# Embedding gathers in two bursts, group 2 copied within SBUF, group 1's strips from split weights

**Profiler page.** How to read it: one execution, slowest core, us unless ns; L and a number is a source line. 1 busy time by engine, 2 the same in 40 slices (tenths; PEclk the granted TensorE clock), 3 DMA queues, 4 the chain that set the end, 5 groups by cost and what they waited for, 6 DMA issues and landing times.

```text
span 121.5 us, 1888 instructions; the slowest of 8 cores (112.2 to 121.5 us)
## 1 busy us (share of the span) xinstructions
PE 107.0 (88%) x578; PEld 79.0 (65%) x578; DVE 76.1 (63%) x206; ACT 58.0 (48%) x192; POOL 80.6 (66%) x78
## 2 busy tenths in 40 slices
PE   3982954999999996897599999989999999999992
PEld 2761733645474463585388888677888888887991
DVE  3005211726878999959949775968957895991010
ACT  0500130136976960678135468964658667712021
POOL 1877771000489999999999999999757959930000
PEclk9999555569999999999959999999999999999999
DMA  0671799217200022700000023799893000000000
GB/s 7 144 221 8 247 262 343 30 47 204 78 3 8 8 21 74 252 6 3 3 0 11 3 21 60 236 302 309 274 337 111 3 0 0 0 0 5 0 0 0
DMA packets 10067, 11.05 MB, mean 91 GB/s; under 512 B 4754, under 2 KB 8655, under 8 KB 9930
## 3 DMA queue, kind: packets, MB, share of 16 engines
q1 hardware_dynamic: 8982, 9.76, 27.0%
q10 hardware_dynamic: 404, 1.02, 2.9%
q0 software_dynamic: 672, 0.17, 1.4%
HBM read 10.75 MB, written 0.19 MB: 90 GB/s over the span
## 4 chain that ended last, share of the span: by engine, by line
PE 56%; DVE 15%; DMA 13%; another core or an unknown queue 5%; issue 5%; SPq 3%; ACTq 1%; ACT 0%; DVEq 0%
PE strip L866 9%; PE strip L884 8%; PE strip L880 8%; PE strip L881 8%; DVE z L554 7%; PE acc L840 6%; DMA w_mirror<-in_w_lower 5%; DVE scaled L587 5%; PE acc L913 4%; DMA shifted<-x_fields 4%; PE strip L897 3%; DMA found<-in_tables,rows 2%; DMA x_fields<-found 1%; DMA ids_sb<-in_ids 1%
## 5 line engine op out<-in xcount | busy, mean ns | idle before, releaser
L474 POOL TENSOR_TENSOR added<-added,product 128x512 f32<-128x512 f32 x22 | 30.0, 1365 | 18.4 <-ACT product L711 17.4
L587 DVE SCALAR_TENSOR_TENSOR scaled<-strip,x_t,scaled 128x128 f32<-128x128 f32 x128 | 35.4, 343 | 7.2 <-PE strip L884 4.9
L711 ACT ACTIVATE product<-strip,x_t 128x128 f32<-128x128 f32 x88 | 25.2, 372 | 16.8 <-PE strip L884 11.3
L880 PE MATMUL strip<-w_hi,x_hi 128*128 128x512 f32 (+1 forms) x60 | 27.4, 456 | 0.0
L458 POOL DMA_INDIRECT found<-in_tables,rows x21 | 21.3, 1015 | 4.8 <-issue 3.7
L884 PE MATMUL strip<-w_hi,x_lo 128*128 128x512 f32 (+1 forms) x60 | 23.9, 399 | 0.0
L881 PE MATMUL strip<-w_lo,x_hi 128*128 128x512 f32 (+1 forms) x60 | 23.8, 396 | 0.0
L840 PE MATMUL acc<-z,w 117*128 117x256 f32 (+1 forms) x70 | 17.6, 381 | 5.0 <-issue 3.2
L840 PEld LDWEIGHTS acc<-z,w 117*128 117x128 f32 x70 | 13.1, 220 | 10.9 <-DVE z L554 4.8
L866 PE MATMUL strip<-w_raw,x_first 128*128 128x512 f32 (+1 forms) x40 | 20.1, 626 | 0.0
L554 DVE TENSOR_TENSOR z<-shifted,thrice 117x512 f32<-117x512 f32 (+1 forms) x12 | 14.2, 1187 | 1.0 <-issue 1.0
(11 more groups left out here) (80 smaller groups left out, 104.4 us busy)
## 6 DMA issues: line engine op xcount, KB each, us to landing
w<-in_L_rec_f SPq DMA_DIRECT2D x1, 2496.0 KB, 13.0
shifted<-x_fields SPq DMA_DIRECT2D x9, 273.0 KB
w_raw<-in_L_rec_f SPq DMA_DIRECT2D x4, 512.0 KB
wt<-in_W_top SPq DMA_DIRECT2D x1, 768.0 KB, 14.7
wt<-in_W_top SPq DMA_DIRECT2D x1, 512.0 KB, 15.4
w_raw<-in_L_rec_f SPq DMA_DIRECT2D x1, 448.0 KB
w<-in_w_upper ACTq DMA_DIRECT2D x1, 409.5 KB
w_mirror<-in_w_lower ACTq DMA_DIRECT2D x1, 409.5 KB
```

The costliest lines, as they stand in the source:

```text
L474: pool.tensor_tensor(added[:, u % 2, :, :], added[:, u % 2, :, :], product[:, product_number(u, k) % PRODUCTS, :, :], ALU.add).then_inc(ad ...
L587: dve.scalar_tensor_tensor(into, strip[:, slot_of_strip(q) % Y_BANKS, j, :], x0_t[:, u, f:f + 1], onto, ALU.mult, ALU.add).then_inc(scale_ ...
L711: last = act.activation(into[:, j, :], strip[:, slot_of_strip(q) % Y_BANKS, j, :], ACT.Copy, scale=x0_t[:, u, f:f + 1])
L880: pe.matmul(into, x1_hi[:, columns], hi, start=True, stop=False)
```

**Old kernel.**

| what | value |
|---|---|
| time, median of 3 runs | 124.88 us (123.07 to 125.28) |
| the profiled execution's own time | 123.32 us |
| its span, slowest core (core 7) | 121.5 us |
| spans of the eight cores | 112.2 to 121.5 us |
| busy share PE / DVE / ACT / POOL | 88% / 63% / 48% / 66% |
| core 7, 12 to 20 us: PE clock, DMA share, rate | 0.53, 0.86, 273 GB/s |
| core 7, 20 to 26 us: PE busy, clock | 4.80 of 6.00 us, 0.50 |
| core 7, 42 to 50 us: PE, DVE busy | 6.49, 8.00 of 8.00 us |
| core 7, 80 to 100 us: PE busy, clock | 19.87 of 20.00 us, 1.00 |
| DVE products z (L554), waits put down to "remote", 12 to 60 us | 6.8 us in 3 waits |
| start of the first strip matmuls (L866), core 7 | 23.62 us |
| first scaling on DVE (L587), core 0 / core 7 | 18.29 / 27.01 us |

**Task.**

```python
e = jnp.stack([tbl_0[ids[:, 0]], ..., tbl_38[ids[:, 38]]], axis=1)      # (512, 39, 16)
x0 = xk = e
outs = []
for W in (f0, f1, f2):                # f0: (39*39, 128); f1, f2: (128*39, 128)
    b, f, d = x0.shape
    g = xk.shape[1]
    z = jnp.einsum('bfd,bgd->bfgd', x0, xk).reshape(b, f * g, d)
    xk = jnp.einsum('bpd,pm->bmd', z, W)
    outs.append(xk)
z = jnp.sum(jnp.concatenate(outs, axis=1), axis=-1)                      # (512, 384)
h = jnp.concatenate([z, dense_ctx], axis=1)
h = jnp.maximum(h @ W_top1 + b_top1, 0.0)
h = jnp.maximum(h @ W_top2 + b_top2, 0.0)
y = h @ W_top3
```

**Modification.** GpSimd issues the gathers of groups 0 and 1 (six), sums the two halves of w0 in two parts, waits for strip 0, and then issues the five of group 2; the other ten stand between the additions of subs 0 to 3. Group 0's rows are spread gather by gather, and its tripled fields come from a second set of picking matmuls. Only the first piece of w1 is loaded once group 0's rows are there, the other four once group 1's are. Group 2's rows are copied from SBUF to SBUF, and its shifted and tripled fields are selected by matmuls. Group 1's strips are three fp32r matmuls of split x1 and w1; so all five pieces of w1 are split during strips 0 to 9 (three low parts by VectorE, two by GpSimd). In subs 0 to 2 VectorE scales six strips and ScalarE four.

```diff
-Z_SLOTS = 3
+Z_SLOTS = 4
...
-BY_ACT = ((0, 2, 4, 6, 8),) * (SUBS - 2) + ((0, 3, 5, 8), (0, 2, 4, 6))
+BY_ACT = ((0, 3, 5, 8),) * 3 + ((0, 2, 4, 6, 8),) * (SUBS - 5) + ((0, 3, 5, 8), (0, 2, 4, 6))
...
-HIGH_W1_AT = {3: 1, 6: 2, 11: 3, 14: 4}
-LOW_W1_AT = {9: 1, 15: 2}
+HIGH_W1_AT = {0: 0, 2: 1, 4: 2, 6: 3, 8: 4}
+LOW_W1_AT = {1: 0, 4: 1, 9: 2}
...
-GATHERS_AHEAD = FIRST_GATHER[3] + 2
-GATHERS_IN = {(0, 0): 1, (0, 1): 1, (0, 2): 1, (1, 0): 1, (1, 1): 1, (1, 2): 1, (2, 0): 1, (2, 2): 1}
-W1_BY_POOL_IN = {(1, 0): 0, (1, 1): 1}
+W0_FIRST = 4
+GATHERS_AHEAD = FIRST_GATHER[2]
+GATHERS_BEHIND = FIRST_GATHER[3]
+GATHERS_IN = {(0, 0): 2, (0, 1): 2, (1, 0): 1, (1, 1): 1, (2, 0): 1, (2, 1): 1, (3, 0): 1, (3, 1): 1}
+W1_BY_POOL_IN = {(0, 0): 0, (0, 1): 1}
...
+    1: Plan(split=2, thrice=4, tiles=(4, 6), products=(5, 7), x0_t=8, kept=8, layer0=(9, 9), x1=9),
+    2: Plan(split=11, thrice=12, tiles=(13, 14, 15, 16), products=(14, 15, 16, 17), x0_t=12, kept=12,
+            layer0=(18, 18, 19, 19), x1=19),
+    3: Plan(split=28, tiles=(), thrice=None, x0_t=29, kept=30, products=(34, 35, 36, 37), layer0=(36, 37, 38, 39), x1=39),
+    4: Plan(split=48, tiles=(), thrice=None, x0_t=49, kept=50, products=(51, 52, 54, 55), layer0=(53, 54, 56, 57), x1=58),
...
+            def move(g):
+
+                for k in range(GATHERS[g]):
+                    sp.wait_ge(gathered[g][k], 16)
+                    begin, end = AT_ONCE[g] * k, min(AT_ONCE[g] * k + AT_ONCE[g], FIELDS)
+                    sp.dma_start(x0[begin:end, columns_of(g)].rearrange("f (b d) -> f b d", d=D),
+                                 found[0:(end - begin) * GROUP_B[g], FIRST_GATHER[g] + k, :]).then_inc(x0_in[g], 16)
...
-            sp.wait_ge(gathered[0], 16 * GATHERS[0])
-            for i in range(W1_PIECES):
+            wait_gathered(sp, 0)
+            load_w1(0)
+            wait_gathered(sp, 1)
+            for i in range(1, W1_PIECES):
                 load_w1(i)
-            for g in range(PICKED, GROUPS):
+            for g in range(PICKED, SELECTED):
+                move(g)
+            for g in range(SELECTED, GROUPS):
                 write(g)
                 read(g)
...
             for n in range(GATHERS_AHEAD):
                 gather(n)
+            pool.wait_ge(w0_in, 32)
+            for tiles in (slice(0, W0_FIRST), slice(W0_FIRST, T0)):
+                pool.tensor_tensor(w0[:, tiles, :], w0[:, tiles, :], w0_mirror[:, tiles, :], ALU.add).then_inc(w0_ready, 1)
+            pool.wait_ge(strip_ready, 1)
+            for n in range(GATHERS_AHEAD, GATHERS_BEHIND):
+                gather(n)
             pool.wait_ge(mask_in, 16)
-            later = GATHERS_AHEAD
+            later = GATHERS_BEHIND
...
-            dve.wait_ge(w0_in, 32)
-            dve.tensor_tensor(w0[:], w0[:], w0_mirror[:], ALU.add).then_inc(w0_ready, 1)
             dve.wait_ge(select_in, 16)
             dve.tensor_copy(select[:], select_raw[0:PART_ROWS, :]).then_inc(select_ready, 1)
-            spread_found(0)
+            for part in range(GATHERS[0]):
+                spread_found(0, part)
             low_x0(0)
             for i in range(TURNS[0]):
                 products0(0, i)
-            low_w1(0)
             sum_x1(0)
...
             act.wait_ge(ids_in, 16)
+            act.dma_start(select_raw[:], a["select"]).then_inc(select_in, 16)
             act.dma_start(w0[:], a["w0_upper"]).then_inc(w0_in, 16)
+            act.wait_ge(select_in, 16)
             act.dma_start(w0_mirror[:], a["w0_lower"]).then_inc(w0_in, 16)
-            act.dma_start(select_raw[:], a["select"]).then_inc(select_in, 16)
...
-                if g < PICKED:
-
-                    pe.wait_ge(x1_first_ready, g + 1)
+                if g == 0:
+
+                    pe.wait_ge(x1_first_ready, 1)
                     pe.wait_ge(w1_in[strip_fields(k)[-1] // W1_PIECE], 16)
                     pe.matmul(into, x1_first[:, columns], w1_raw[:, of, :].rearrange("p f m -> p (f m)"),
                               start=True, stop=True).then_inc(strip_ready, 1)
                     return
...
-                if u == subs_of(PICKED).start:
+                if u == subs_of(1).start:
...
             keep_warm(WARM_UP)
             pick_x0(0)
+            pick_thrice()
             keep_warm(WARM_PARTS)
             pe.wait_ge(select_ready, 1)
-            select_thrice(0)
+            pe.wait_ge(x0_hi_ready, 1)
+            pe.wait_ge(x0_lo_ready, 1)
             for i in range(TURNS[0]):
                 select_tiles(0, i)
             keep_warm(WARM_PRODUCTS)
-            pe.wait_ge(w0_ready, 1)
             for i in range(TURNS[0]):
+                pe.wait_ge(w0_ready, 1 if tiles_of(0, i)[-1] < W0_FIRST else 2)
                 layer0(0, i)
```

More of the change, by code:

```diff
@@ L49 @@
 GATHERS = [-(-FIELDS // at_once) for at_once in AT_ONCE]
+GATHERED_IN = [[1] * GATHERS[0], [GATHERS[1]], [1] * GATHERS[2]] + [[count - 1, 1] for count in GATHERS[3:]]
 PICKED = 2
+SELECTED = 3
 FIRST_GATHER = [sum(GATHERS[:g]) for g in range(GROUPS + 1)]
@@ L58 @@
 ROWS = PER_TILE * FIELDS
-AGAIN = [0] * PICKED + [-(-(PER_TILE * T0 - 1) // at_once) for at_once in AT_ONCE[PICKED:]]
-PLACES = [0] * PICKED + [(FIELDS + at_once * again) * size * D
-                         for at_once, again, size in zip(AT_ONCE[PICKED:], AGAIN[PICKED:], GROUP_B[PICKED:])]
-Z_SLOTS = 3
+AGAIN = [0] * SELECTED + [-(-(PER_TILE * T0 - 1) // at_once) for at_once in AT_ONCE[SELECTED:]]
+PLACES = [0] * SELECTED + [(FIELDS + at_once * again) * size * D
+                           for at_once, again, size in zip(AT_ONCE[SELECTED:], AGAIN[SELECTED:], GROUP_B[SELECTED:])]
+Z_SLOTS = 4
 BANK = 512
@@ L108 @@
 Y_BANKS = 7
-WARM_UP = 21
+WARM_UP = 20
 WARM_PARTS = 1
@@ L115 @@
 TOP2 = H2 // P
[L119 to L128, removed]
-GATHERS_AHEAD = FIRST_GATHER[3] + 2
-GATHERS_IN = {(0, 0): 1, (0, 1): 1, (0, 2): 1, (1, 0): 1, (1, 1): 1, (1, 2): 1, (2, 0): 1, (2, 2): 1}
-W1_BY_POOL_IN = {(1, 0): 0, (1, 1): 1}
+W0_FIRST = 4
[3 more added lines that the diff above has]
+W1_BY_POOL_IN = {(0, 0): 0, (0, 1): 1}
 class Plan(NamedTuple):
+    split: int
+    thrice: int
+    tiles: tuple
+    products: tuple
     x0_t: int
-    products: list
-    layer0: list
+    kept: int
+    layer0: tuple
     x1: int
+SPREAD_AT = 1
 PLANS = {
-    (STRIPS, 4): Plan(3, [2, 3, 5, 7], [6, 7, 8, 9], 9),
-    (2 * STRIPS, 4): Plan(8, [8, 10, 12, 14], [11, 13, 15, 17], 18),
+    1: Plan(split=2, thrice=4, tiles=(4, 6), products=(5, 7), x0_t=8, kept=8, layer0=(9, 9), x1=9),
[3 more added lines that the diff above has]
+    4: Plan(split=48, tiles=(), thrice=None, x0_t=49, kept=50, products=(51, 52, 54, 55), layer0=(53, 54, 56, 57), x1=58),
 }
@@ L161, in group_of @@
     return max(g for g in range(GROUPS) if FIRST_B[g] <= SUB_B * u)
[L164 to L170, removed]
 def tiles_of(g, i):
@@ L312, in build_program @@
         thrice_bank = [strip_flat[:, 2, 0:picked_width], acc0[:, BANK - picked_width:BANK]]
-        turn_bank = [[strip_flat[:, Y_BANKS - TURNS[0] + i, :] for i in range(TURNS[0])], [acc0[:]] * TURNS[1]]
+        thrice_bank += [acc0[:, 0:D * size] for size in GROUP_B[PICKED:]]
+        turn_bank = [[strip_flat[:, Y_BANKS - TURNS[0] + i, :] for i in range(TURNS[0])]]
+        turn_bank += [[acc0[:]] * turns for turns in TURNS[1:]]
         x0_t_bank = [turn_bank[0][-1]] + [acc0[:]] * (GROUPS - 1)
@@ L321, in build_program @@
         pick_in = sem("pick_in")
+        pick_thrice_ready = sem("pick_thrice_ready")
         w0_in = sem("w0_in")
@@ L334, in build_program @@
         parts_set = sem("parts_set")
-        gathered = [sem(f"gathered_{g}") for g in range(GROUPS)]
+        gathered = [[sem(f"gathered_{g}_{part}") for part in range(len(GATHERED_IN[g]))] for g in range(GROUPS)]
         written = [sem(f"written_{g}") for g in range(GROUPS)]
@@ L382, in diagonal, with wait_gathered @@
                                      mask[:].rearrange("p (b o) -> p b o", o=1).to_broadcast([P, SUB_B, FG]), ALU.mult)
+        def wait_gathered(eng, g):
+            for part, count in enumerate(GATHERED_IN[g]):
+                eng.wait_ge(gathered[g][part], 16 * count)
         def at_least(eng, s, value):
@@ L396, in write @@
             def write(g):
-                sp.wait_ge(gathered[g], 16 * GATHERS[g])
+                wait_gathered(sp, g)
                 whole = GATHERS[g] - 1
@@ L457, in gather @@
                 g = max(g for g in range(GROUPS) if FIRST_GATHER[g] <= n)
+                part = max(i for i in range(len(GATHERED_IN[g])) if sum(GATHERED_IN[g][:i]) <= n - FIRST_GATHER[g])
                 pool.indirect_dma_start(
@@ L519, in low_w1, with spread_found @@
                                   ALU.subtract).then_inc(w1_lo_ready, 1)
-            def spread_found(g):
+            def spread_found(g, part):
+                begin, count = sum(GATHERED_IN[g][:part]), GATHERED_IN[g][part]
                 dve.wait_ge(mask_in, 16)
[L524 to L529, removed]
```

(88 more changed lines are left out.)

26 lines of the change are left out of this document (13 added, 13 removed).

**After the run.** Run time went up by 7.7%.

The changed kernel took 133.78 us (median of 4 runs, 132.9 to 135.65) against 124.78 us (123.07 to 125.28) for the kernel before: it is slower by 9.0 us. The ratio is 1.0766 with a 95% interval of 1.0514 to 1.1018; it leaves out the executions in which one die showed a lower clock and a longer time than the other.

The account below looks back on a forecast made before the run. It took a serial chain with unexplained waits up to strip 0, and VectorE in strips 10 to 19, to bind. Sum: 2 + 6 + 2.6 - 1 = 9.6 us, so 124.9 - 9.6 = 115.3 us, range 110.5 to 121.

Parts of the forecast that it names:

- 2.6 us less work for VectorE: Group 2's four products, read from PSUM: 0.68 us instead of 1.33 us for each 512 columns, 2.6 us gained.
- VectorE binds in this stretch: Strips 10 to 19: VectorE is busy 8.00 of 8.00 us and TensorE bends to it; no separate size.
- x0 some 2 us earlier: Before strip 0: w0 sum moved to GpSimd and each gather spread as it lands bring x0 about 2 us earlier.
- 6 us of waits gone: Before strip 0, slowest core: 6 us of the 6.8 us of unexplained waits, three of them before products, disappear.
- the two start terms: Before strip 0: x0 about 2 us earlier, and 6 us of the 6.8 us of waits gone.
- The pause of the gathers: Start: only six gathers issued ahead, expected to help remove waits; the rival had delayed gathers crowding strips 0 to 9.
- The three matmuls, booked as a loss of 1 us: Group 1's ten strips: 0.70 us instead of 0.44 us each, 2.6 us more TensorE, 1 us counted on the path.
- The crowding of strips 0 to 9: In the rival case, five splits, six VectorE strips and delayed gathers in strips 0 to 9 cost 4.6 us.
- The named rival: Waits come from the w1 load and stay; crowded strips 0 to 9 cost 4.6 us: about 125 us; no chance given.
- From strip 20 on nothing changes.: Strips 20 to the end: no change in time expected, so no term in the sum.
- The price of a product from SBUF: Group 2's products: 2.66/2 = 1.33 us for each 512 columns before, against 0.68 us from PSUM.

**Why the prediction was wrong.**

The forecast was 115.3 us, faster by 9.6 us; the kernel became slower by 9.0 us. Point by point:

- **The main cause, which the sum did not hold at all.** The prediction booked the new way of group 2 (its fields selected by matmuls, its products read from PSUM) as 2.6 us less work for VectorE, and counted nothing for the selection matmuls and for the order that they bring. All four sets of selected fields go through one PSUM bank, so each waits for VectorE's product of the one before, and the second of these products stands in VectorE's queue behind the scaling of the strip that TensorE has just finished. In strips 10 to 19 TensorE waited 1.8 us before that selection on every core, and 2.1 to 3.4 us for products in all, and it ran part of the stretch at half clock; the stretch took 20.1 us instead of 13.9 us. With only group 2 fetched by HBM again the stretch took 13.4 us and the kernel 126.62 us, 1.0091 times the kernel before (0.9954 to 1.0228) instead of 1.0766 times. With the products merely one strip earlier in VectorE's queue, and no work removed, the stretch took 16.8 us and the kernel 129.21 us: half of the 6.7 us is order alone. The step that failed is that VectorE binds in this stretch, so that what VectorE saves is gained: after the change VectorE was busy 10.46 of 20.00 us and nothing was gained by it. The page "PSUM — Partial Sum Buffer" of the Trainium skill, section "Engine vs sequencer instructions", says that VectorE's queue is strictly first in, first out, and that matmuls keep program order; the traces agree, as strips that needed nothing of the product waited with the selection.
- **x0 some 2 us earlier.** This step failed. x0 came 0.9 us later on the slowest core (13.56 against 12.63 us), and as the median of the cores at 12.8 to 13.7 us in seven profiles with the new start, against 12.5 us before. On the slowest core a spread took 2.58 us, where two of them took 0.49 us, while GpSimd summed w0, the work that had been moved away to save 1.09 us of VectorE.
- **6 us of waits gone.** On the slowest core they did go: the four products ran in one piece of 1.57 us. But only three of the eight cores had such waits of 5 us and more (5.0, 5.9 and 6.8 us; the other five 0.2 to 1.4 us), and even the slowest core kept only 3.1 us: the first product came 1.35 us later, and the matmuls of layer 0, which had run inside the waits, stood behind the products at half clock and cost 2.3 us. In the seven profiles the latest core started strip 0 at 20.3 to 21.4 us, against 23.6 us before, but the median of the cores at 17.2 to 20.8 us, against 19.7 us. So the two start terms, 8 us in the sum, were worth 2 to 3 us on the latest core and nothing that can be told on the median one. What the waits were was not found; that the new start removes them is what the traces show.
- **The pause of the gathers was not free.** The prediction saw in it relief for the start, and a danger only for strips 0 to 9. In the kernel before with only the new start, strips 0 to 9 took 12.9 us as ever, but strips 10 to 19 took 19.9 us, as group 2's rows were read back from HBM so late that VectorE stood 3.51 us before the first product. The kernel took 130.95 us beside 125.34 us, and the median core some 3 us more; in the profiled execution two cores were also granted a clock of 0.81 from 53 us on. In the changed kernel, group 2 no longer takes that way, and pays the selection in its place.
- **The three matmuls, booked as a loss of 1 us.** This term has the wrong sign. The prediction read four records in 1.77 us as four strips and took 0.44 us for a strip; they are two strips, as the trace has 40 records for 20 strips. An fp32 strip is 0.88 us, and three fp32r matmuls, 0.70 us, are less work, 1.8 us for ten strips. With one fp32 matmul for each strip of group 1 again the kernel took 133.57 us and the stretch 20.3 us: neither way was it on the path.
- **The crowding of strips 0 to 9.** The named rival expected the old waits to stay, and five splits, six strips on VectorE and the gathers to crowd strips 0 to 9. The waits went, but these strips did take 3.0 us more. The splits have no share in it: with them moved back late, strips 0 to 9 still took 16.1 us. What is left is the sixth strip on VectorE, which puts scalings right ahead of the low part and the products that TensorE waits for (2.6 us of waits, 0.2 us with five strips). The two kernels compared differ in the places of two gathers as well, so this share is shown for the two together, and only the waits speak for VectorE.
- **"From strip 20 on nothing changes."** It was 2.3 us more: 1.6 us less in strips 20 to 29 and 3.9 us more in strips 30 to 59. Gathers put 9 us earlier gave 1.3 us of it back in strips 50 to 59. In strips 40 to 49 the matmul that turns x0 waited 1.6 us as only one strip lies between it and the split that it needs; that was read from the trace and not tried by itself.
- **The price of a product from SBUF.** The 1.33 us taken for a product of 512 columns was the price beside a busy GpSimd. In the changed kernel with group 2 by HBM and late splits of w1, one such product from SBUF took 0.68 us while GpSimd stood idle, as long as one from PSUM. So the saving of 0.65 us each was a saving of contention and not of the source.

**What to carry to other kernels.**

Before moving a stage from DMA to matmuls between other work, write down for each hand-over what stands ahead of it in both queues: a matmul that waits for a product that waits behind the scaling of the last matmul costs a full round trip (1.8 us here), and every later matmul pays it. When waits are to be removed, ask also what ran inside them: it has to run afterwards. Low busy shares on all engines over a longer stretch are the mark of it, and moving one instruction up a queue is the cheapest test. A busy share of 100% on one engine tells what binds now, not what will bind once the order changes; and when gathers are delayed to relieve the start, count forward to the strip that consumes them. Before a price is taken from a row of a trace, count the records against the calls in the kernel: one call can be two records.

**What the runs showed of the hardware.**

A VectorE operation on two SBUF operands can take many times its own length beside GpSimd: a product of 117x256 took 3.50 us and not 0.41 us beside an addition and then a split of w1, and a spread of 128 columns took 2.58 us beside the sum of w0. The same product from PSUM held 0.68 us for 512 columns beside GpSimd's additions. One fp32 matmul with 512 columns is two records of 0.44 us each at full clock, and three fp32r matmuls of the same size take 0.70 us together. Waits can also cost beyond themselves: on all eight cores of the changed kernel TensorE was granted 1.2 GHz in place of 2.4 in a part of strips 10 to 19, and matmuls that start 0.23 us apart at full clock started 0.43 us apart. They need not: with one matmul for each strip, two cores had the same wait of 1.8 us and stayed at full clock. Core 7 of the changed kernel:

```profile
49.81 0.63 PE L918 MATMUL strip<-w_hi,x_hi 128*128 128x512 f32 x1
50.05 1.12 DVE L609 SCALAR_TENSOR_TENSOR scaled<-strip,x_t,scaled 128x128 f32<-128x128 f32 x4 [1.96 <-PE strip L922]
50.23 0.63 PE L919 MATMUL strip<-w_lo,x_hi 128*128 128x512 f32 x1
50.66 0.56 PE L922 MATMUL strip<-w_hi,x_lo 128*128 128x512 f32 x1
```
